# Two input transposes moved behind the first V product in TensorE's order

## The edit

In the first half (`g == 0`), the two fronts of the second half (pieces 2 and 3) were turned after the fourth product (n = 3, the second Q). They are now turned after the fifth (n = 4, the first V). The order of all other engines stays.

```diff
                     else:
                         project(g, i, m, bank, both).then_inc(S["proj"], 1)
-                    if g == 0 and n == 3:
+                    if g == 0 and n == 4:
                         pe.wait_ge(S["f_lo"], 2)
                         front(2)
                         front(3)
```

## What the kernel has to compute

```python
def _L0_attn_ref(x, W, b):
    qkv = x @ W + b
    q, k, v = jnp.split(qkv, 3, axis=-1)
    qn = q / jnp.linalg.norm(q, axis=1, keepdims=True)
    kn = k / jnp.linalg.norm(k, axis=1, keepdims=True)
    kv = jnp.sum(kn * v, axis=1, keepdims=True)
    return qn * kv
...
x = x + _layernorm(_L0_attn_ref(_layernorm(x, axis=-1), L0_attn_W, L0_attn_b), axis=-1)
...
```

## Where the time went without the edit

| what | us |
|---|---|
| median of the timed runs | 261.94 (261.04 to 289.08) |
| the profiled execution, its time | 262.26 |
| span of its slowest core, core 0 | 260.3 |
| spans of the eight cores | 257.6 to 260.3 |
| TensorE busy, core 0 | 246.3 (95%) |
| VectorE, ScalarE, GpSimd busy | 180.4, 126.2, 94.0 |

### Its profile

How to read it: one execution, slowest core, us unless ns; L and a number is a source line. 1 busy time by engine, 2 the same in 40 slices (tenths; PEclk the granted TensorE clock), 3 DMA queues, 4 the chain that set the end, 5 groups by cost and what they waited for, 6 DMA issues and landing times.

```text
span 260.3 us, 4117 instructions; the slowest of 8 cores (257.6 to 260.3 us)
## 1 busy us (share of the span) xinstructions
PE 246.3 (95%) x1467; PEld 211.9 (81%) x1467; DVE 180.4 (69%) x410; ACT 126.2 (48%) x236; POOL 94.0 (36%) x121
## 2 busy tenths in 40 slices
PE   7999798999999999999998999999999979999993
PEld 5888448888888888888887888889888648999993
DVE  4889877988989955517796342447974686557765
ACT  2689903475464543333514244553434463566323
POOL 3167445776867650004391001801300241610003
PEclk9999989999999999999999999999999999999999
DMA  5963300132231014000000039000000000000002
GB/s 140 234 191 97 121 0 5 60 119 92 93 86 37 3 20 182 3 0 0 3 0 0 0 109 350 8 3 0 0 0 3 0 0 4 0 0 0 3 3 81
DMA packets 8387, 13.32 MB, mean 51 GB/s; under 512 B 1408, under 2 KB 7456, under 8 KB 8112
## 3 DMA queue, kind: packets, MB, share of 16 engines
q1 hardware_dynamic: 8368, 13.06, 16.4%
HBM read 12.53 MB, written 0.52 MB: 50 GB/s over the span
## 4 chain that ended last, share of the span: by engine, by line
PE 82%; DVE 7%; ACT 4%; issue 4%; DMA 1%; POOL 0%; SPq 0%; DVEq 0%; POOLq 0%; ACTq 0%
PE ps L363 25%; PE ps L365 24%; PE ps L364 24%; PE ps L373 3%; PE ps L379 2%; DMA x<-x_in 1%; DVE xn L988 1%; PE ps L643 1%; DVE ps L1080 1%; PE ps L518 1%; PE ps L396 1%; PE ps L557 1%; ACT qT L803 1%; ACT ps L768 1%; ACT ps L762 1%
## 5 line engine op out<-in xcount | busy, mean ns | idle before, releaser
L363 PE MATMUL ps<-xl,wfh 128*128 128x512 f32 (+1 forms) x136 | 52.6, 387 | 2.7 <-DVE xl L996 1.4
L364 PE MATMUL ps<-xh,wfh 128*128 128x512 f32 (+1 forms) x136 | 51.8, 381 | 0.0
L365 PE MATMUL ps<-xh,wfl 128*128 128x512 f32 (+1 forms) x136 | 51.8, 381 | 0.0
L822 ACT ACTIVATE hh<-hid 128x512 fp32r<-128x512 f32 x32 | 20.2, 632 | 49.0 <-DVE hid L1153 49.0
L1159 DVE TENSOR_TENSOR hl<-hid,hh 128x512 fp32r<-128x512 f32 x32 | 29.3, 916 | 15.4 <-ACT hh L822 15.4
L365 PE MATMUL ps<-wfh,hl 128*128 128x256 f32 x128 | 36.2, 283 | 0.0
L364 PE MATMUL ps<-wfh,hh 128*128 128x256 f32 x128 | 36.2, 283 | 0.0
L363 PE MATMUL ps<-wfl,hh 128*128 128x256 f32 x128 | 36.0, 281 | 0.0
L1153 DVE TENSOR_TENSOR hid<-hid,ps 128x512 f32<-128x512 f32 x32 | 21.7, 677 | 20.0 <-PE ps L365 12.7
L1515 POOL TENSOR_TENSOR weight<-code,sc 128x384 f32<-128x384 fp8e4 x32 | 32.1, 1026 | 9.2 <-DVE code L1055 9.2
L363 PEld LDWEIGHTS ps<-xl,wfh 128*128 128x128 f32 x136 | 25.6, 189 | 7.4 <-DVE xl L996 1.6
(11 more groups left out here) (209 smaller groups left out, 560.6 us busy)
## 6 DMA issues: line engine op xcount, KB each, us to landing
pk<-packed SPq DMA_DIRECT2D x16, 192.0 KB, 2.5
sc<-scales SPq DMA_DIRECT2D x16, 192.0 KB
w1raw<-w SPq DMA_DIRECT2D x1, 1408.0 KB, 8.2
w2raw<-w SPq DMA_DIRECT2D x1, 1408.0 KB, 12.8
x<-x_in SPq DMA_DIRECT2D x4, 256.0 KB, 4.1
wcraw<-wl SPq DMA_DIRECT2D x1, 1024.0 KB, 5.4
waraw<-wqkv SPq DMA_DIRECT2D x3, 256.0 KB, 4.5
out<-x SPq DMA_DIRECT2D x4, 128.0 KB, 1.8
```

What stands on the lines that cost most here:

```text
L363: pe.matmul(dst, ah, bl, start=start and k == 0, stop=False, skip_group_check=not group_check)
L364: pe.matmul(dst, ah, bh, start=False, stop=False, skip_group_check=not group_check)
L365: last = pe.matmul(dst, al, bh, start=False, stop=stop and k == n - 1, skip_group_check=not group_check)
L822: act.activation(hh[n % SLOTS][:], hid[par][:], ACT.Copy).then_inc(S["hid_hi"], 1)
```

## A guess before measuring

The prediction took ScalarE, without a gap from its copy of the turned fronts to its last square, to bound the kernel: 261.94 us plus 0 to 0.9 us, likeliest 0.3, forecast as 262.2 us, range 261.0 to 263.4.

## Timing with the edit

Run time stayed within half a per cent, up by 0.34%.

The changed kernel takes 262.29 us (median; 261.41 to 263.41), the kernel before 261.34 us in as many timed runs. The ratio is 1.0034, with a 95% interval of 1.0021 to 1.0047: a loss of 0.3%, about 0.9 us. The median of 261.94 us shown above was of three runs (261.04, 261.94 and 289.08 us). Medians here are over all timed runs of a kernel, while ratios, spans and counts of cores leave out the few runs that were slow because the cores of a die ran at a lower clock, such as the one of 289.08 us.

A forecast was written before the change was run, and what follows sets the result against it.

The forecast's parts named there:

- TensorE neither gains nor loses: First half, 15 to 19 us: V product (1.40 us) moves ahead of eight transposes; second half's K product starts at same time.
- The V product being ready sooner helps nothing: First half: V product ready about 0.9 us sooner, but VectorE reads it after both low parts, so nothing starts earlier.
- What moves is ScalarE's copy: ScalarE's copy of the turned fronts comes later: loss 0 to 0.2 us on core 0, up to 0.9 on core 1.
- The hope that later waits for TensorE would swallow part of it: Core 1: ScalarE's later waits for TensorE may absorb part of the up to 0.9 us loss; no size given for the part.
- The rival: Slowest core has core 1's spacing, full 0.9 us passes, second half's low part slips as much again: 263.7 us; no separate chance.
- The discount: At the kernel's end: core 1 ends 2.7 us before core 0, and the metric is the slowest core; likeliest total loss 0.3.

## Afterwards

### Why the time came out as forecast, and the loss three times as large

**The main cause.** Moving the transposes behind the V product made ScalarE wait for them on most cores, and most of that delay reached the column totals that the rest of the kernel needs: the copies came 0.54 us later on average over the cores, counted from the end of the second Q product, and the totals 0.41 us. ScalarE's order is fixed, and it has hardly a gap between its copies of the turned pieces and its last square. Shown three ways: the totals came 9.7 us after the copies on every core of the changed kernel (9.7 to 10.1 before); with TensorE's old order and a useless copy on ScalarE that took 0.5 us, the kernel lost the same 0.34% (262.31 us); with TensorE's new order and ScalarE given its second Q to work on in the meantime, most of the loss went (261.59 us, ratio 1.0004, with an interval up to 1.0025). In that last kernel TensorE waited up to 1.28 us for the low parts, so that not all of the delay was gone.

**The delay is only about half of the loss.** The other half is the granted clock, of which the forecast had no term. TensorE's products end when they did, what it waits for next comes later, so its pause ahead of the attention's transposes grew from 0.9 to 1.8 us on cores that had been ahead. After such a pause the clock fell to half (0.50 between 32 and 33 us on core 0) on one core or other in 14 of 20 runs, against 3 of 34 before, and that core, some 1.3 us longer than its neighbours, mostly set the run. With the pause filled by one more product whose result nobody reads, the changed kernel took 261.81 us and no core lost its clock; the rest, about 0.5 us, is the delay.

**TensorE neither gains nor loses: right in its own order.** The forecast had TensorE reach the second half's K product at the same time, and that product began at 19.01 us on core 0, at 18.98 before. (The six starts from 17.58 to 18.98, by which the forecast timed the moved product, are those of the second V product; the first, at 15.34 to 16.74 after the change, takes the same 1.40 us.) What was missed is that a TensorE that is on time and waits longer pays in clock.

**The V product being ready sooner helps nothing: right.** VectorE still takes it behind the low parts. The chain of core 1 after the change, in order of time (start, us, what):

```profile
18.00 0.67 DVE xl L996
18.67 0.74 DVE ps L1080 x2
```

**What moves is ScalarE's copy, by nothing on core 0 and by up to 0.9 us on core 1: right.** The copies moved by 0.01 and 0.95 us, the totals by 0.02 and 0.75 us. The hope that later waits for TensorE would swallow part of it held for 0.2 us. The rival, that the second half's low parts slip behind the copies by as much again, did not come on these cores: on core 1 they began at 17.40 us, at 17.36 before. Of the eight cores only core 6 shows a marked wait of TensorE for them, 0.40 us.

**The discount was wrong.** The step that failed is that core 1 ends 2.7 us before core 0 and the metric is the slowest core, so that a loss on core 1 would hardly count. It took one profiled run's slowest core for a fixed one. Core 0 was last there in good part through its half clock (0.67 of full speed between 30 and 34 us), which has no fixed core: in the other runs the cores lie close together, and the median span of cores that kept their clock went from 258.7 to 259.3 us, 0.6 us. Nor is the lead a property of a core: core 0 had none to lose because ScalarE had stood 1.05 us for packed weights there, where core 1 shows no such wait. The forecast put the loss at 0.3 us; measured were 0.9 us.

**Why the time still agreed.** 262.2 us were forecast and 262.29 us measured, but from a base of 261.94 us (three runs, of which one took 289.08 us), which more runs put at 261.34 us. Two errors of 0.6 us cancelled, so the agreement of the time is luck; within 2% was never in doubt, the size of the loss was.

### What to carry to other kernels

An order change that leaves the busiest engine's work alone can still move the lead of a second engine with a fixed order: read how long the consumer finds its input waiting, core by core, and count the loss on each, since the slowest core changes from run to run. If an engine's order must move, give the consumer other ready work for the time, as the second Q here, and count what comes later for it: here the low parts, for which TensorE then waited. Where a later hand-over stretches TensorE's pause, look at the granted clock of the next few us, over several runs.

### What the runs showed of the hardware

The granted clock fell after pauses of TensorE that were short, and not always: in the profiles, the cores that lost it had paused for 1.79 us (before, core 0), 1.82 us (after, core 0) and 1.90 and 1.91 us (with ScalarE's extra copy), while cores 1, 2 and 7 of the changed kernel kept it after the same 1.82 to 1.83 us. In the two kernels with an added product and the one where ScalarE's wait was filled, whose profiles show pauses under 1 us on every core, none of 264 cores (80, 88 and 96 over the timed runs) lost it. From the start of the attention's transposes to the next block's first transposes it took 7.8 to 8.4 us on hit cores and 6.8 us on spared ones, so one fall cost 1.0 to 1.5 us.

The Trainium skill, in "TensorE: Matmul & The Clock Gate", section "What's actually happening", says that the clock gate shows two states, 1.2 and 2.4 GHz, and that the watch on TensorE's activity runs freely, not from the kernel's start. The trace agrees on the levels (0.50 and 1.00 in windows of 1 us on core 0), and a free watch fits that nearly equal pauses, 1.82 to 1.83 us on four cores of one run, were followed by a fall on one and not on the others; no run here shows the watch itself.
